# Three PSUM banks for the scores of exponentials, three for maxima in pieces of at most 512 columns, in a two-layer transformer kernel

## The chip, the cores and the metric

The kernel runs on one core of one Trainium2 chip. The time is the device time of one execution in microseconds; given are the median and the extremes of several executions. Engines are named as in the profile: PE multiplies matrices, DVE works on vectors, ACT computes functions such as the exponential, POOL is the general engine, SP issues transfers. All products land in PSUM, eight banks of 512 floats per partition.

## What is computed

Two blocks act on x of shape (4, 1024, 128). The first (linear attention, a squared-ReLU FFN that drives a spiking count) is not touched. The second is causal softmax attention with 16 heads of 8 and rotary positions, beside an FFN with FP4 rounding in blocks of 16:

```
scores = einsum("bthd,bshd->bhts", q, k) / sqrt(dh)
scores = scores + causal                      # -inf above the diagonal
weights = softmax(scores, axis=-1)
out = einsum("bhts,bshd->bthd", weights, v).reshape(b, seq, d) @ Wo
h = silu(fp4_linear(x, w_gate)) * fp4_linear(x, w_up)
ffn = fp4_linear(h, w_down)
```

## The kernel before

The first phase, up to about 310 us, is the first layer and the projections of the second. The second phase walks over 16 groups n, each four heads of one batch entry. For a group the kernel needs the row maxima of the scores and then the exponentials with the maximum subtracted. The scores are therefore computed twice.

**Maxima.** A unit u is one block of 128 query rows of one head: `UNITS[u] = (tb, j)`, with tb + 1 blocks of 128 key columns. There are 32 in a group: four each of 128, 256, 384, 512, 640, 768, 896 and 1024 columns, in this order (u = 0 to 31). `score_max` (L734) computes a unit on PE with one matmul per 512 columns; `row_max` (L1607) takes the maximum on DVE with one instruction (and a read of its accumulator), after adding the causal strip. Bank `max_bank(u)` of PA holds a unit: units up to 512 columns rotate over four banks, wider ones over two pairs. PE waits on `max_taken` until the unit whose banks it needs is taken. The maxima of group n + 1 are computed while group n is worked on; those of group 0 stand alone before it.

**Exponentials.** `STEPS` has 12 steps k per group, cut in `PIECES[k]` pieces, 38 pieces e (0 to 37) a group. `score` (L748) writes a piece into one of two banks of PB and waits for the exponential two before; ACT (L1137) takes it. `probs_v` (L768, matmuls L780), called "the product" below, multiplies the finished exponentials of two older steps by v; it stands at the second (or only) piece of each odd step.

**FFN.** Between the pieces PE works on one FFN tile: `gate_up` (L798) after pieces 0, 8, 12, `down` (L820) of the group before after piece 16, transposes after others. `after(e)` in `pe_group` is this list. DVE adds the result of `down` to x in `add_ffn` (L1661) at the start of step 5, and puts the steps of the FP4 rounding (`fp4_x`, `fp4_h`) between the maxima, two per unit; `norm_o` (L1615) scales an output at steps 8 and 10.

**Order.** Each engine's order is written out in the code: in `pe_group`, unit u stands behind the piece that `units_of` gives it. In the part of interest: units 16 to 19 behind pieces 12 to 14, `down` behind piece 16, unit 20 behind piece 18, 21 behind 20, 22 behind 22, the product at piece 24, unit 23 behind 26, 24 behind 28, 25 behind 30, 26 behind 31 with a product, 27 and 28 both behind 32, 29 behind 34, 30 behind 36, 31 behind 37 and then a product. DVE takes unit 20, four FP4 steps, unit 21, two steps, unit 22, one step, unit 23. POOL's `split_m` (L1277) splits the maxima into three bf16 parts once 16 units are taken.

**Last group.** Group 15 has no maxima to compute ahead. In their place `turn_heads` (L827), `take_heads` (L1668), `project_out` (L838) and `finish` (L1674) run the output projection of what is done; the banks 2 and 3 of PA alternate for `project_out`.

Of the kernel before, what the change touches and what calls it, by code (L numbers as in the profile page):

```python
# [92 lines left out]
def build(nc, x, wqkvT, wp0T, bp0, wdwc, bdwc, wfcT, wpfT, nscale, wq, wk, wv, wo, wgu, wd,  # L93
          ident_d, blockones_d, headsel_d, cossin_d, strip_d, out):
    ctx = ExitStack()
    with ctx:
# [124 lines left out]
        mx = w2([2, CT, HG])  # L221
        mres = w2([CT, HG])
# [97 lines left out]
        m_split = sem("m_split")  # L320
        m_turned = sem("m_turned")
# [93 lines left out]
        def max_bank(u):  # L415

            return u % 4 if u < 16 else 2 * (u % 2)
# [117 lines left out]
        def _(pe):  # L535
# [198 lines left out]
            def score_max(n, par, u):  # L734

                tb, j = UNITS[u]

                used = {0: -1, 1: -1, 2: 0, 3: 0, 16: 14, 17: 16}.get(u, u - 3 if u < 16 else u - 1)
                if not (isinstance(n, int) and n == 0 and used <= 0):
                    pe.wait_ge(max_taken, 32 * n + used)  # L740
                w = (tb + 1) * P
                for s0 in range(0, w, 512):
                    sw = min(512, w - s0)
                    last = mm(PA[:, max_bank(u) + s0 // 512, 0:sw], qst[par][0:KA, j, tb * P:(tb + 1) * P],  # L744
                              kst[par][0:KA, j, s0:s0 + sw], start=True, stop=True)
                last.then_inc(max_scored, 1)

            def score(n, par, k, p):  # L748

                c, s = STEPS[k]  # L750
                off, w, e = START[k], WIDTH[k], NP_ * n + BEFORE[k] + p
                if not (isinstance(e, int) and e < 2):
                    pe.wait_ge(exp_ready, e - 1)
                for h in range(HP[k]):
                    last = mm(PB[:, (BEFORE[k] + p) % 2, h * w:(h + 1) * w],  # L755
                              kst[par][0:KM, HP[k] * p + h, s * P:(s + 1) * P],
                              qst[par][0:KM, HP[k] * p + h, c * W + off:(c + 1) * W], start=True, stop=True)
                last.then_inc(scored, 1)
# [79 lines left out]
            def project_out(k):  # L838

                pe.wait_ge(oT_ready, k + 1)  # L840
                if k >= 2:
                    pe.wait_ge(xo_ready, 1 + k - 1)
                for i in range(CT):
                    last = mm(PA[:, 2 + k % 2, i * P:(i + 1) * P], oT[k % 2][:, i * P:(i + 1) * P], w_o[:, :],
                              start=True, stop=True)
                last.then_inc(wo_ready, 1)
# [9 lines left out]
            def pe_group(n, par, first, final):  # L856
# [46 lines left out]
                for k, (c, s) in enumerate(STEPS):  # L903
# [20 lines left out]
                    if final and OUT_STEP <= k < OUT_STEP + EARLY_OUT:  # L924
                        if k == OUT_STEP:
                            pe.wait_ge(max_taken, len(UNITS) * NG)
                        turn_heads(k - OUT_STEP)
# [17 lines left out]
        def _(act):  # L945
# [154 lines left out]
            def act_group(n, par, first, final):  # L1100
# [30 lines left out]
                for k, (c, s) in enumerate(STEPS):  # L1131
# [3 lines left out]
                    for p in range(PIECES[k]):  # L1135
                        act.wait_ge(scored, NP_ * n + BEFORE[k] + p + 1)
                        av(probs[k % SLOTS][:, hp * p:hp * (p + 1), off:W],  # L1137
                           PB[:, (BEFORE[k] + p) % 2, 0:hp * w].rearrange("p (h t) -> p h t", h=hp),
# [10 lines left out]
        def _(pool):  # L1149
# [127 lines left out]
            def split_m(n, c):  # L1277

                pool.wait_ge(max_taken, 32 * n + 16 * (c + 1))
# [78 lines left out]
        def _(dve):  # L1358
# [299 lines left out]
            for u in range(EARLY):  # L1658
                row_max(0, u)

# [13 lines left out]
            def finish(k):  # L1674
# [5 lines left out]
                v.tensor_tensor(xo[k % 2][:, :, :], PA[:, 2 + k % 2, :].rearrange("p (i c) -> p i c", i=CT),  # L1680
                                x_all[:, CT * k:CT * (k + 1), :], ALU.add).then_inc(xo_ready, 1)

            def dve_group(n, par, first, final):
                ix = ih = 0
                for k in range(NS):
# [11 lines left out]
                    for z in range(max(len(units), 2)):  # L1697
                        if z < len(units):
# [3 lines left out]
                            row_max(n + 1, u)  # L1702

# [58 lines left out]
```

## Time and profile before

| | |
|---|---|
| median of 3 executions | 947.85 us (946.84 to 947.9) |
| profiled execution | 949.35 us, its span 947.6 us |
| busy: PE, DVE, ACT, POOL | 767.7, 718.0, 494.2, 461.6 us |
| L1612, all row maxima (x512) | 378.0 us |
| L1137, exponentials in area (x512) | 284.8 us |
| L755, scores of exponentials (x768) | 216.6 us |
| L744, scores of maxima (x768) | 201.2 us |

The span runs from the first instruction to the last. A busy time is the time in which the engine had at least one instruction under way; time between is idle and is put down to what released the next instruction. The granted clock of PE is at its full level from about 345 us on.

### The profile page before, as it was taken

The numbers are of one execution on the slowest core, as the hardware profiler recorded it, in microseconds if no ns is written. First come the engines' busy times: TensorE is split into PE (matmuls) and PEld (weight loads), VectorE is DVE, ScalarE is ACT, GpSimd is POOL, SyncE is SP. The second block draws the span as 40 slices with busy tenths as digits, with TensorE's granted clock in tenths as the row PEclk, the third lists the DMA queues.
The fourth block names the chain that finished last, engine by engine and source line by source line (L and its number), as shares of the span: only waits on it lengthen the run. The fifth ranks groups of instructions, "written<-read, shape, count | busy, mean of one in ns | idle before, by whom it ended". The sixth has DMA issues, their size and how long they took to land.

```text
span 947.6 us, 14530 instructions
## 1 busy us (share of the span) xinstructions
PE 767.7 (81%) x4843; PEld 390.7 (41%) x4843; DVE 718.0 (76%) x1748; ACT 494.2 (52%) x996; POOL 461.6 (49%) x677
## 2 busy tenths in 40 slices
PE   2649768777752799898898998888999989889887
PEld 1437546454541133343433433434344334343354
DVE  5795896969732988778788787787877877878733
ACT  0333324325201066666666766766666667666663
POOL 5422373453627445545455446455554564555422
PEclk9889979979967589999999999999999999999999
DMA  6100011020131222021020220220201202200002
GB/s 199 33 1 1 1 34 34 1 68 0 34 67 54 47 35 35 2 35 26 10 35 6 31 36 2 34 33 4 35 16 21 36 1 35 35 2 1 2 24 67
DMA packets 26905, 27.79 MB, mean 29 GB/s; under 512 B 3024, under 2 KB 20304, under 8 KB 26704
## 3 DMA queue, kind: packets, MB, share of 16 engines
q1 hardware_dynamic: 26832, 26.87, 14.1%
q8 instruction: 39, 0.64, 0.3%
q14 instruction: 34, 0.28, 0.1%
HBM read 18.08 MB, written 8.39 MB: 28 GB/s over the span
## 4 chain that ended last, share of the span: by engine, by line
PE 54%; DVE 18%; ACT 15%; issue 10%; POOL 3%; DVEq 0%; ACTq 0%; POOLq 0%
PE PC L780 14%; PE PB L755 11%; ACT area L1137 8%; PE PA L744 8%; PE PD L804 4%; PE PD L823 3%; PE PA L625 2%; PE PA L633 2%; ACT area L1087 2%; DVE area L1510 2%; DVE area L1478 2%; DVE PA L1612 2%; PE PA L587 1%; ACT area L1116 1%; PE PD L815 1%
## 5 line engine op out<-in xcount | busy, mean ns | idle before, releaser
L1612 DVE CUSTOM_DVE_ANT_0 PA<-PA,strip 128x896 f32<-128x896 f32 (+7 forms) x512 | 378.0, 782 | 65.7 <-PE PA L744 61.6
L1137 ACT ACTIVATE area<-PB 128x512 f32<-128x512 f32 (+1 forms) x512 | 284.8, 587 | 155.3 <-PE PB L755 154.9
L755 PE MATMUL PB<-area 99*128 99x512 bf16 (+3 forms) x768 | 216.6, 331 | 51.4 <-ACT area L1137 28.8
L744 PE MATMUL PA<-area 96*128 96x512 bf16 (+3 forms) x768 | 201.2, 338 | 30.7 <-DVE area L1612 28.3
L755 PEld LDWEIGHTS PB<-area 99*128 99x128 bf16 x768 | 66.4, 97 | 179.2 <-ACT area L1137 103.3
L1324 POOL TENSOR_SCALAR_AFFINE_SELECT area<-area 128x256 f32<-128x256 f32 x160 | 64.5, 407 | 130.8 <-ACT area L1137 129.5
L780 PE MATMUL PC<-area 128*32 128x512 f32 (+2 forms) x1152 | 126.2, 541 | 0.0
L744 PEld LDWEIGHTS PA<-area 96*128 96x128 bf16 x768 | 70.9, 99 | 100.6 <-DVE area L1612 60.4
L1324 POOL TENSOR_SCALAR_AFFINE_SELECT cossin<-cossin 128x512 f32<-128x512 f32 (+1 forms) x64 | 44.2, 691 | 121.1 <-ACT cossin L1137 121.1
L561 PE MATMUL PC<-ident,area 128*128 128x128 f32 x128 | 22.8, 307 | 68.0 <-DVE area L1510 37.6
L1612 DVE DVE_READ_ACCUMULATOR2_ANT area<- 128x1 f32 x512 | 73.0, 143 | 0.0
L1137 ACT ACTIVATE cossin<-PB 128x384 f32<-128x384 f32 (+1 forms) x96 | 50.2, 526 | 43.1 <-PE PB L755 42.5
L1186 POOL TENSOR_TENSOR area<-area 128x1024 f32<-128x1024 f32 x8 | 20.0, 2501 | 79.8 <-ACT area L983 79.8
L780 PEld LDWEIGHTS PC<-area 128*32 128x32 f32 x1152 | 27.7, 108 | 56.4 <-issue 40.6
L561 PEld LDWEIGHTS PC<-ident,area 128*128 128x128 f32 x128 | 16.0, 155 | 78.6 <-issue 58.4
L804 PE MATMUL PD<-w_gu,area 128*128 128x512 f32 (+3 forms) x128 | 48.4, 480 | 0.0
L633 PE MATMUL PA<-area,ws 128*128 128x512 f32 x64 | 40.4, 768 | 5.5 <-ACT area L993 5.5
L1665 DVE TENSOR_TENSOR x_all<-PD,x_all 128x256 f32<-128x256 f32 x16 | 6.8, 424 | 44.5 <-PE PD L823 44.5
L966 ACT ACTIVATE area<-PB 128x512 f32<-128x512 f32 x32 | 18.8, 588 | 40.8 <-PE PB L598 40.7
L1201 POOL TENSOR_TENSOR area<-area 128x512 bf16<-128x512 f32 x16 | 20.5, 1302 | 32.4 <-ACT area L1008 32.4
L607 PE MATMUL PB<-w_pf,area 128*128 128x128 f32 x256 | 30.2, 276 | 6.9 <-ACT area L968 6.9
L1374 DVE TENSOR_REDUCE area<-area 128x16 f32<-128x256 f32 (+2 forms) x33 | 22.1, 671 | 16.7 <-POOL area L1272 16.2
(154 smaller groups left out, 1298.9 us busy)
## 6 DMA issues: line engine op xcount, KB each, us to landing
qparts<-area SPq DMA_DIRECT2D x24, 128.0 KB, 2.4
kparts<-area SPq DMA_DIRECT2D x24, 128.0 KB, 2.4
area<-qparts SPq DMA_DIRECT2D x16, 192.0 KB
area<-kparts SPq DMA_DIRECT2D x16, 192.0 KB
x_all<-in SPq DMA_DIRECT2D x4, 512.0 KB, 4.1
area<-qparts SPq DMA_DIRECT2D x16, 128.0 KB
area<-kparts SPq DMA_DIRECT2D x16, 128.0 KB
out<-area SPq DMA_DIRECT2D x8, 256.0 KB, 2.3
```

The source lines that it names most:

```text
L561: last = tr(PC[:, i * P:(i + 1) * P], tile(i), ident[:, :])
L607: last = mm(PB[:, 0, i * P:(i + 1) * P], h0[:, f, i * P:(i + 1) * P], w_pf[:, f, :], start=(f == 0), stop=(f == FB - 1))
L633: last = mm(PA[:, 2 * (1 - z) + n, :], ws[:, 2 * z + n, :], xaT[:, c * W:(c + 1) * W], start=True, stop=True)
L744: last = mm(PA[:, max_bank(u) + s0 // 512, 0:sw], qst[par][0:KA, j, tb * P:(tb + 1) * P], kst[par][0:KA, j, s0:s0 + sw], start=True, stop= ...
L755: last = mm(PB[:, (BEFORE[k] + p) % 2, h * w:(h + 1) * w], kst[par][0:KM, HP[k] * p + h, s * P:(s + 1) * P], qst[par][0:KM, HP[k] * p + h, ...
L780: last = mm(PC[32 * j:32 * j + 32, off:W], vg[par][:, s, j, :], probs[k % SLOTS][:, j, off:W], start=(s == 0), stop=(k in (FIRST1 - 1, NS ...
L804: last = mm(PD[:, a0 - f0:a1 - f0], xqT[:, i * P:(i + 1) * P], w_gu[:, a0 - i * 2 * I1:a1 - i * 2 * I1], start=True, stop=True)
L823: last = mm(PD[:, i * P:(i + 1) * P], hT[:, i, m, :], w_d[:, m, :], start=(m == 0), stop=(m == IB - 1))
L1137: av(probs[k % SLOTS][:, hp * p:hp * (p + 1), off:W], PB[:, (BEFORE[k] + p) % 2, 0:hp * w].rearrange("p (h t) -> p h t", h=hp), ACT.Exp).t ...
L1324: nc.gpsimd.affine_select(out=pr, in_=pr, pattern=[[0, HG // nm], [1, P]], compare_op=ALU.is_ge, fill=0.0, base=0, channel_multiplier=-1). ...
L1374: return v.tensor_reduce(amax, src, AX_X, ALU.max, apply_absolute_value=True)
L1612: v.tensor_tensor_reduce(scores, scores, strip[:, T - w:T], 1.0, -3.4e38, ALU.add, ALU.max, mx[:, tb // CT, tb % CT, j:j + 1]).then_inc(ma ...
```

## The change

`score` uses three banks: two of PB and bank 3 of PA (`score_bank`). It waits for the exponential three before. The maxima have banks 0 to 2 of PA. A unit wider than 512 columns becomes two pieces (`CHUNKS`, numbered through by `CHUNK0`, `NCK` = 48 a group), each with its own matmul, wait and count on `max_scored`, its own instruction on DVE and count on `max_taken`. PE waits until the piece three before is taken. The maxima of second pieces go to `mx2`, and once a group `join_m` joins them into `mx`; `split_m` of the second half waits for it. `add_ffn` stays at the start of step 5. `project_out` writes bank 2 of PA, only the last k writes PC, and each waits for the `finish` before it.

```
+        CHUNKS = [1 if tb < CT else 2 for tb, _ in UNITS]
+        CHUNK0 = [sum(CHUNKS[:u]) for u in range(len(UNITS) + 1)]
+        NCK = CHUNK0[len(UNITS)]
+        def score_bank(e):
+            return PA[:, 3, :] if e % 3 == 2 else PB[:, e % 3, :]
+        def out_bank(k):
+            return PC[:, :] if k == NK - 1 else PA[:, 2, :]
...
-                used = {0: -1, 1: -1, 2: 0, 3: 0, 16: 14, 17: 16}.get(u, u - 3 if u < 16 else u - 1)
-                if not (isinstance(n, int) and n == 0 and used <= 0):
-                    pe.wait_ge(max_taken, 32 * n + used)
-                for s0 in range(0, w, 512):
+                for z in range(CHUNKS[u]):
+                    ck, s0 = CHUNK0[u] + z, 512 * z
                     sw = min(512, w - s0)
-                    last = mm(PA[:, max_bank(u) + s0 // 512, 0:sw], qst[par][0:KA, j, tb * P:(tb + 1) * P],
-                              kst[par][0:KA, j, s0:s0 + sw], start=True, stop=True)
-                last.then_inc(max_scored, 1)
+                    if n > 0 or ck > 2:
+                        pe.wait_ge(max_taken, NCK * n + ck - 2)
+                    mm(PA[:, ck % 3, 0:sw], qst[par][0:KA, j, tb * P:(tb + 1) * P],
+                       kst[par][0:KA, j, s0:s0 + sw], start=True, stop=True).then_inc(max_scored, 1)
...
-                if not (isinstance(e, int) and e < 2):
-                    pe.wait_ge(exp_ready, e - 1)
+                if e > 2:
+                    pe.wait_ge(exp_ready, e - 2)
...
-                if k >= 2:
-                    pe.wait_ge(xo_ready, 1 + k - 1)
+                if 1 <= k < NK - 1:
+                    pe.wait_ge(xo_ready, 1 + k)
...
-                hold(dve, max_scored, 32 * n + u + 1)
-                scores = PA[:, :, :].rearrange("p a b -> p (a b)")[:, 512 * max_bank(u):512 * max_bank(u) + w]
-                v.tensor_tensor_reduce(scores, scores, strip[:, T - w:T], 1.0, -3.4e38, ALU.add, ALU.max,
-                                       mx[:, tb // CT, tb % CT, j:j + 1]).then_inc(max_taken, 1)
+                for z in range(CHUNKS[u]):
+                    ck, s0 = CHUNK0[u] + z, 512 * z
+                    sw = min(512, w - s0)
+                    m = (mx if z == 0 else mx2)[:, tb // CT, tb % CT, j:j + 1]
+                    dve.wait_ge(max_scored, NCK * n + ck + 1)
+                    scores = PA[:, ck % 3, 0:sw]
+                    v.tensor_tensor_reduce(scores, scores, strip[:, T - w + s0:T - w + s0 + sw], 1.0, -3.4e38, ALU.add,
+                                           ALU.max, m).then_inc(max_taken, 1)
+            def join_m(n):
+                dve.wait_ge(max_taken, NCK * (n + 1))
+                v.tensor_tensor(mx[:, 1, :, :], mx[:, 1, :, :], mx2[:, 1, :, :], ALU.max).then_inc(m_joined, 1)
```

PE, in a middle group, behind `down`: the scores of pieces 19 and 20 with unit 21, a transpose of the attention output, pieces 21 and 22 with unit 22, and then the product. Before:

```order
L755 MATMUL PB<-area 128x512 [waits exp_ready] x2
L744 MATMUL PA<-area 128x512 [waits max_taken]
L744 MATMUL PA<-area 128x256
L788 MATMUL PD<-ident,area 128x128 [waits oc_ready,x2_ready]
L788 MATMUL PD<-ident,area 128x128 x3
L755 MATMUL PB<-area 128x512 [waits exp_ready] x2
L744 MATMUL PA<-area 128x512 [waits max_taken]
L744 MATMUL PA<-area 128x256
L755 MATMUL PB<-area 128x384 [waits exp_ready] x2
L780 MATMUL PC<-area 32x512 [waits oc_ready,exp_ready]
```

Now (L764 is `score`, L754 `score_max`, L797 the transpose, L789 the product):

```order
L764 MATMUL PB<-area 128x512 [waits exp_ready] x2
L754 MATMUL PA<-area 128x512 [waits max_taken]
L754 MATMUL PA<-area 128x256 [waits max_taken]
L797 MATMUL PD<-ident,area 128x128 [waits oc_ready,x2_ready]
L797 MATMUL PD<-ident,area 128x128 x3
L764 MATMUL PA<-area 128x512 [waits exp_ready]
L764 MATMUL PB<-area 128x512 [waits exp_ready]
L754 MATMUL PA<-area 128x512 [waits max_taken]
L754 MATMUL PA<-area 128x256 [waits max_taken]
L764 MATMUL PB<-area 128x384 [waits exp_ready]
L764 MATMUL PA<-area 128x384 [waits exp_ready]
L789 MATMUL PC<-area 32x512 [waits oc_ready,exp_ready]
```

No instruction has changed places; the score bank rotates over PB, PB, PA, and the second matmul of each unit, which had no wait, has one of its own on `max_taken`, between which and the product only two scores stand.

DVE in the same place, directly behind the addition of the FFN: unit 20, four steps of the FP4 rounding, unit 21 and two steps more. Before:

```order
L1612 ISA PA,area<-PA,strip 128x768 [waits max_scored]
L1612 ISA area 128x1
L1649 SCALAR_TENSOR_TENSOR area<-area 128x704 [waits hq_ready,hgu_ready,tanh_ready]
L1374 TENSOR_REDUCE area<-area 128x44 [waits ffn_chain]
L1376 TENSOR_SCALAR area<-area 128x44 [waits ffn_chain]
L1378 RECIPROCAL area<-area 128x44 [waits ffn_chain]
L1612 ISA PA,area<-PA,strip 128x768 [waits max_scored]
L1612 ISA area 128x1
L1380 SCALAR_TENSOR_TENSOR area<-area 128x704 [waits ffn_chain]
L1384 TENSOR_SCALAR area<-area 128x704 [waits ffn_chain]
```

Now, from the second piece of unit 20 on (L1628 is `row_max`, L1670 and L1386 to L1396 the FP4 steps):

```order
L1628 ISA PA,area<-PA,strip 128x256 [waits max_scored]
L1628 ISA area 128x1
L1670 SCALAR_TENSOR_TENSOR area<-area 128x704 [waits hq_ready,hgu_ready,tanh_ready]
L1386 TENSOR_REDUCE area<-area 128x44 [waits ffn_chain]
L1388 TENSOR_SCALAR area<-area 128x44 [waits ffn_chain]
L1390 RECIPROCAL area<-area 128x44 [waits ffn_chain]
L1628 ISA PA,area<-PA,strip 128x512 [waits max_scored]
L1628 ISA area 128x1
L1628 ISA PA,area<-PA,strip 128x256 [waits max_scored]
L1628 ISA area 128x1
L1392 SCALAR_TENSOR_TENSOR area<-area 128x704 [waits ffn_chain]
L1396 TENSOR_SCALAR area<-area 128x704 [waits ffn_chain]
```

Each wide unit is now two instructions with a read each; the addition ahead of them and the FP4 steps stand where they stood.

PE at the end of the same group, from the scores of piece 32 with units 27 and 28 to those with unit 29. Before:

```order
L755 MATMUL PB<-area 128x256 [waits exp_ready]
L755 MATMUL PB<-area 128x256
L744 MATMUL PA<-area 128x512 [waits max_taken]
L744 MATMUL PA<-area 128x384
L744 MATMUL PA<-area 128x512 [waits max_taken]
L744 MATMUL PA<-area 128x512
L815 MATMUL PD<-ident,area 128x128 [waits hq_ready,ot_ready]
L815 MATMUL PD<-ident,area 128x128 x3
L755 MATMUL PB<-area 128x512 [waits exp_ready] x2
L744 MATMUL PA<-area 128x512 [waits max_taken]
L744 MATMUL PA<-area 128x512
```

Now:

```order
L764 MATMUL PB<-area 128x256 [waits exp_ready]
L764 MATMUL PB<-area 128x256
L754 MATMUL PA<-area 128x512 [waits max_taken]
L754 MATMUL PA<-area 128x384 [waits max_taken]
L754 MATMUL PA<-area 128x512 [waits max_taken] x2
L824 MATMUL PD<-ident,area 128x128 [waits hq_ready,ot_ready]
L824 MATMUL PD<-ident,area 128x128 x3
L764 MATMUL PA<-area 128x512 [waits exp_ready]
L764 MATMUL PB<-area 128x512 [waits exp_ready]
L754 MATMUL PA<-area 128x512 [waits max_taken] x2
```

Four matmuls under two waits have become four matmuls with a wait each.

## Rows read from the trace of the kernel before

**Rows 1.** Waits from 370 to 910 us: total, times, longest (us).

```profile
DVE PA L1612 <- PE PA L744: 55.7, 98, 1.2
...
DVE x_all L1665 <- PE PD L823: 33.0, 14, 2.4
...
PE PB L755 <- ACT area L1137: 25.9, 59, 0.6
...
PE PB L755 <- ACT cossin L1137: 9.9, 14, 0.7
```

**Rows 2.** Busy by window: length, PE, PEld, DVE, ACT, POOL, clock, DMA.

```profile
408.36:425.70 17.34, 15.89 (x123) 7.77 (x120) 12.73 (x48) 11.95 (x23) 8.65 (x18) 1.00 0.28 37
425.70:434.60 8.90, 7.57 (x46) 2.73 (x44) 8.29 (x17) 6.18 (x14) 3.09 (x7) 1.00 0.00 0
434.60:446.02 11.42, 10.49 (x73) 4.40 (x74) 9.75 (x20) 7.05 (x15) 8.23 (x9) 1.00 0.07 17
408.36:446.02 37.66, 33.95 (x240) 14.90 (x237) 30.77 (x83) 25.18 (x51) 19.97 (x34) 1.00 0.15 22
```

**Rows 3.** Timeline of DVE's maxima: start, duration, instruction.

```profile
410.31 0.33 DVE L1612 CUSTOM_DVE_ANT_0 PA<-PA,strip 128x128 f32<-128x128 f32 x1
...
410.55 0.47 DVE L1612 CUSTOM_DVE_ANT_0 PA<-PA,strip 128x256 f32<-128x256 f32 x1
...
421.77 0.14 DVE L1612 DVE_READ_ACCUMULATOR2_ANT area<- 128x1 f32 x1
...
443.86 1.27 DVE L1612 CUSTOM_DVE_ANT_0 PA<-PA,strip 128x1024 f32<-128x1024 f32 x1
...
445.04 1.27 DVE L1612 CUSTOM_DVE_ANT_0 PA<-PA,strip 128x1024 f32<-128x1024 f32 x1
```

**Rows 4.** Timeline of PE in one group, with the idle time before.

```profile
411.66 0.34 PE L755 MATMUL PB<-area 99*128 99x384 bf16 x1 [0.37 <-ACT area L1137]
...
421.97 0.45 PE L744 MATMUL PA<-area 96*128 96x512 bf16 x2 [0.49 <-DVE area L1612]
...
423.09 0.39 PE L755 MATMUL PB<-area 99*128 99x512 bf16 x1 [0.46 <-ACT area L1137]
...
428.89 0.49 PE L744 MATMUL PA<-area 96*128 96x512 bf16 x2
...
429.93 0.34 PE L755 MATMUL PB<-area 99*128 99x384 bf16 x1 [0.34 <-ACT area L1137]
430.19 1.92 PE L780 MATMUL PC<-area 128*32 128x512 f32 x16
...
434.75 0.39 PE L755 MATMUL PB<-area 99*128 99x512 bf16 x1 [0.71 <-ACT cossin L1137]
...
439.44 0.97 PE L744 MATMUL PA<-area 96*128 96x512 bf16 x4
...
442.93 0.39 PE L755 MATMUL PB<-area 99*128 99x512 bf16 x1 [0.59 <-ACT area L1137]
...
444.59 1.50 PE L780 MATMUL PC<-area 128*32 128x512 f32 x16
446.02 0.39 PE L755 MATMUL PB<-area 99*128 99x512 bf16 x1
```

**Rows 5.** Timeline of DVE in the same group.

```profile
425.84 0.42 DVE L1665 TENSOR_TENSOR x_all<-PD,x_all 128x256 f32<-128x256 f32 x1 [2.36 <-PE PD L823]
426.60 0.97 DVE L1612 CUSTOM_DVE_ANT_0 PA<-PA,strip 128x768 f32<-128x768 f32 x1 [0.34 <-PE PA L744]
...
427.48 0.89 DVE L1649 SCALAR_TENSOR_TENSOR area<-area 128x704 f32<-128x704 f32 x1
...
429.89 0.94 DVE L1612 CUSTOM_DVE_ANT_0 PA<-PA,strip 128x768 f32<-128x768 f32 x1
...
440.02 1.10 DVE L1612 CUSTOM_DVE_ANT_0 PA<-PA,strip 128x896 f32<-128x896 f32 x1 [1.00 <-PE PA L744]
```

**Rows 6.** Timeline of PE in the last group.

```profile
919.27 1.16 PE L844 MATMUL PA<-w_o,area 128*128 128x128 f32 x8 [0.20 <-DVE area L1672]
```

More of the change, by code:

```diff
@@ L221, in build @@
         mx = w2([2, CT, HG])
+        mx2 = w2([2, CT, HG])
         mres = w2([CT, HG])
@@ L320, in build @@
         m_split = sem("m_split")
+        m_joined = sem("m_joined")
         m_turned = sem("m_turned")
@@ L751, in score @@
                 off, w, e = START[k], WIDTH[k], NP_ * n + BEFORE[k] + p
-                if not (isinstance(e, int) and e < 2):
-                    pe.wait_ge(exp_ready, e - 1)
+                if e > 2:
+                    pe.wait_ge(exp_ready, e - 2)
                 for h in range(HP[k]):
-                    last = mm(PB[:, (BEFORE[k] + p) % 2, h * w:(h + 1) * w],
+                    last = mm(score_bank(e)[:, h * w:(h + 1) * w],
                               kst[par][0:KM, HP[k] * p + h, s * P:(s + 1) * P],
@@ L840, in project_out @@
                 pe.wait_ge(oT_ready, k + 1)
-                if k >= 2:
-                    pe.wait_ge(xo_ready, 1 + k - 1)
+                if 1 <= k < NK - 1:
+                    pe.wait_ge(xo_ready, 1 + k)
                 for i in range(CT):
-                    last = mm(PA[:, 2 + k % 2, i * P:(i + 1) * P], oT[k % 2][:, i * P:(i + 1) * P], w_o[:, :],
+                    last = mm(out_bank(k)[:, i * P:(i + 1) * P], oT[k % 2][:, i * P:(i + 1) * P], w_o[:, :],
                               start=True, stop=True)
@@ L925, in pe_group @@
                         if k == OUT_STEP:
-                            pe.wait_ge(max_taken, len(UNITS) * NG)
+                            pe.wait_ge(max_taken, NCK * NG)
                         turn_heads(k - OUT_STEP)
@@ L1137, in act_group @@
                         av(probs[k % SLOTS][:, hp * p:hp * (p + 1), off:W],
-                           PB[:, (BEFORE[k] + p) % 2, 0:hp * w].rearrange("p (h t) -> p h t", h=hp),
+                           score_bank(NP_ * n + BEFORE[k] + p)[:, 0:hp * w].rearrange("p (h t) -> p h t", h=hp),
                            ACT.Exp).then_inc(exp_ready, 1)
@@ L1277, in split_m @@
             def split_m(n, c):
-                pool.wait_ge(max_taken, 32 * n + 16 * (c + 1))
+                if c == 0:
+                    pool.wait_ge(max_taken, NCK * n + CHUNK0[16])
+                else:
+                    pool.wait_ge(m_joined, n + 1)
                 if n > 0:
@@ L1659, in _ @@
                 row_max(0, u)
+            join_m(0)
             def add_ffn(n):
@@ L1702, in dve_group @@
                             row_max(n + 1, u)
+                            if u == len(UNITS) - 1:
+                                join_m(n + 1)
                         for _ in range(2):
```

4 lines of the change are left out of this document (1 added, 3 removed).

## The prediction, made before the changed kernel ran

> **What bounds the kernel now.** I read the waits of the second phase first [rows 1], then what each engine does in one group of heads [rows 2], then the single instructions of that group [rows 3 to 5]. The second phase is sixteen groups that repeat: the first `score` of one group starts at 446.02 [rows 4], that of the group before at 408.36, where I cut the windows [rows 2], so a group takes 37.66 us. In it PE is busy 33.95 us, DVE 30.77 and ACT 25.18 [rows 2]. No engine is full. PE is idle 3.71 us, and most of that is visible as five waits for an exponential: 0.37, 0.46, 0.34, 0.71 and 0.59 us, 2.47 in all, beside one of 0.49 for a maximum [rows 4]. Over the phase PE waited 35.8 us for exponentials (the two rows of PE) [rows 1]. DVE waited longer, 55.7 us for scores of maxima and 33.0 us at the addition of the FFN [rows 1]; these cost nothing in themselves, they are the slack that a longer DVE program can eat.
>
> The group has three stretches, named by what stands at their ends [rows 2]. **A**, 408.36 to 425.70, ends with `down`: DVE busy 12.73 of 17.34, much slack. **B**, to 434.60: DVE 8.29 of 8.90. **C**, to 446.02: DVE 9.75 of 11.42. So slack on DVE lies in A, while B and C are nearly full on DVE. A mean over the group hides that, and the change must be priced by stretch.
>
> **The change, part by part.**
>
> *Cost of one more maximum instruction.* Back to back, a 128-column maximum takes 0.24 us from start to start (410.31 to 410.55) and a 1024-column one 1.18 (443.86 to 445.04) [rows 3]. The line through both is 0.134 us per 128 columns plus 0.11 per instruction: 0.65 for 512, 0.91 for 768, 1.04 for 896. The durations in the rows are longer than the starts are apart because the accumulator's read lies beside the next instruction, so adding up means would count it twice. Sixteen of the 32 units of a group are wider than 512 and are cut in two: 16 x 0.11 = 1.8 us. The Trainium skill (Vector Engine (DVE) Microarchitecture Reference, measured stream behaviour on trn2) gives about 75 ns per instruction after overlap for built-in operations, and the same 1.04 ns per column that the line shows; by it the sum would be 1.2 us. This is another operation, and the rows decide. `join_m` is no row of before. Below it is bounded by nothing, above by a whole 128-column maximum plus one 0.2 us handover, 0.44; it is a small operation waiting for the one before it, and I take 0.3. DVE's work grows from 30.77 to about 32.9 us a group: still under 37.66, and so not by itself the bound.
>
> *What is lost: distance between PE and DVE.* Before, PE may have two wide units open (four banks). After, it may have three pieces open, which is one and a half wide units; for narrow units three instead of four. A bank comes back to PE 0.20 us after DVE's instruction is done (accumulator read from 421.77, matmul at 421.97 [rows 3, 4]). A piece that PE starts can be taken about 0.4 us later (0.58 for a unit of two matmuls, 439.44 to 440.02, less 0.2 for the second [rows 4, 5]).
>
> *What is won: the third score bank.* The exponential that a score waits for is one older. ACT is busy only 25.18 of 37.66 [rows 2], so it can keep up; I let all five waits disappear, 2.47 us, as far as nothing else holds PE there.
>
> *A, walked with these numbers.* The 0.37 wait is gone, and PE enters the wide units of 640 about 0.5 us early. There the 19th unit's second piece must wait for the first piece of the 18th, which gives back the lead before the score at 423.09; this score then doesn't wait 0.46. `down` and the addition end 0.5 us early: **-0.5**.
>
> *B.* DVE adds (425.84), takes unit 20 (426.60), does four steps of the FP4 rounding from 427.48, and only then takes unit 21 at 429.89 [rows 5]. Before, PE issues unit 22 at 428.89 without waiting for that, since unit 20 is out of its banks, and reaches the product at 430.19 [rows 4]. After, the second piece of unit 22 needs the first piece of unit 21 done. With the lead of A that is 429.49 + 0.65 + 0.20 = 430.34. PE comes to this place about 0.6 us earlier than it did (A's lead, and a score that waits less), some 2 us too soon, and with it stands the queue behind: two scores, the product, two transposes. The two 384-column scores follow unwaited (about 0.11 for the piece, then 0.42), so the product starts at 430.87 instead of 430.19: **+0.7** against before, with A's lead spent. ACT, which has nothing to do without scores, starves meanwhile. Then the score of 434.75 saves its 0.71, but DVE is full and its second pieces (24, 25, 26) hold PE by turns; I reach the first `score` ahead of unit 27 at 0.35 late instead of 0.7.
>
> *C.* Unit 27 starts on DVE at 440.02 + 0.35 = 440.4. PE used to write units 27 and 28 in one go; now the second piece of 28 waits for the first of 27, 0.85 us, which eats the 0.59 saved at 442.93. Then DVE sets the pace: 27 in two pieces 1.16, 28 in two 1.30, `norm_o` 0.5, 29 in two 1.30, first piece of 30 0.65, bank back 0.20: at 445.46 PE may write the last piece of unit 31. Before, unit 31 is followed by the product at 444.59 and by the next group's score at 446.02 [rows 4]. From the last piece to the product I take 0.3 (an estimate: four matmuls of 512 columns take 0.97 from 439.44, so one lasts about 0.2 before the next, and a small gap), and from product to score it is 1.43: 447.2. So the group ends **1.15 us later**, 38.8 instead of 37.66. Here `join_m` is hidden by the product: DVE ends units and join about 0.3 before PE delivers the next group's first unit. If that cover were gone it would cost its 0.3.
>
> *The ends.* Fifteen such periods (group 0 to the start of group 15): 15 x 1.15 = 17.2. The maxima of group 0, taken alone ahead of it, are DVE's chain already: 16 x 0.11 = 1.8 less the gaps that PE leaves there now, +0.5. Group 15 takes no maxima, so there only the third score bank speaks: up to the 2.5 us of waits of one period, of which I let 1.5 through. Against it `project_out` now waits for the `finish` before it, since one bank serves all but the last; where it already waits for DVE (at 919.27) [rows 6] this adds one addition over 512 columns, about 0.6. Group 15: -0.9.
>
> *Sum*: 17.2 + 0.5 - 0.9 = 16.8 us. The profiled execution is 949.35 us (span 947.6, 1.75 around it); 966.1. It is 1.5 above the median of 947.85, so I expect a median of **964.5 us**, 1.8% slower.
>
> **The rivals.**
>
> *F, the score bank wins: faster.* Then PE's 2.47 us of waits go and the holds at units 22, 28 and 31 don't. For it: it is PE that runs 90% of the group, and DVE has 6.9 us of slack. Against it: the slack lies in A, the holds in B and C. If the holds cost half of what I walked (losses of 3.6 us a group against gains of 2.5 make +1.15; half of 3.6 is 1.8), a group ends 0.7 early: -10.5 for fifteen and -1 at the ends, 936. The point that decides is losses of 2.5 us a group, for instance DVE taking the first piece of unit 21 a microsecond earlier than at 429.5. The Trainium skill (Perfetto Trace Analysis, the section on matmuls) wants independent matmuls to rotate through different banks so that evacuation and matmuls overlap; taken for the scores alone it speaks for F, for the maxima, whose banks fall from four to three, against it. Chance 0.24.
>
> *S, each added instruction costs its full row.* If the accumulator's read (0.14) isn't hidden between pieces, each costs 0.25 instead of 0.11. About ten lie in B's end and C, where DVE sets the pace: 1.4 us more a group, 21 us, 985. Against it: in 410.31 to 410.55 the read is hidden. Chance 0.10.
>
> *N, gains and losses meet within 0.2%* (1.9 us, about what a measurement of this kernel can tell): 948. Chance 0.06. That the change does nothing is excluded, since every group's order and waits differ.
>
> **How the numbers follow.** My forecast, a loss of 0.3 to 1.7 us a group, has 0.60 (its own range 952 to 973); S 0.10, N 0.06, F 0.24. So slower 0.70, same 0.06, faster 0.24. The range reaches down into F, whose lower half it leaves out, to 941, and up to the middle of S, 982; the bounds of `join_m` (nothing to 0.44, at most 2 us in all) lie inside.
>
> **What would show it.** Right: the period of a group near 38.8; a PE wait of about 2 us for DVE between units 21 and 22, just ahead of the product; waits of 0.5 to 1 us at the pieces of 28 to 31; the waits of scores for exponentials nearly gone; ACT idler by the same amount per group; DVE busy about 32.9 a group; 512-column pieces 0.65 apart. Wrong: a DVE start-to-start far from 0.65, a `down` more than 1 us early (A won more), or no wait at unit 22, which would make F true. A wait of PE at `turn_m` for the split behind `join_m`, which I count as hidden (it has some 3 us), would add a loss that I haven't priced.

## The result, and the profile of the changed kernel

Slower, on the side that was forecast: 971.81 us median of 4 runs (968.56 to 975.21) against 947.75 (946.84 to 947.9, 4 runs), a ratio of 1.0256 with a 95% interval of 1.022 to 1.0293. The forecast was 964.5 with a range of 941 to 982. The profiled execution took 975.21 us, so 3.4 more than the median, over this span; the shares below it are those of the chain that ended last.

```profile
span 973.5 us, 15058 instructions
...
PE 49%; DVE 41%; issue 6%; POOL 3%; ACT 1%; DVEq 0%; POOLq 0%; ACTq 0%
```

The waits of the second phase, which answer to [rows 1]:

```profile
DVE PA L1628 <- PE PA L754: 58.7, 82, 2.4
PE PA L754 <- DVE area L1628: 55.5, 99, 1.9
...
DVE x_all L1687 <- PE PD L832: 27.1, 14, 1.9
```

The two rows in which PE waited for an exponential, 35.8 us together, are gone from this list. In their place PE waits 55.5 us for maxima, at most 1.9 at a time. Lines 744, 755, 780, 1612 and 1665 of before are 754, 764, 789, 1628 and 1687 here.

The busy times by window, as in [rows 2]: the group that starts at 454.04, the one before it, the three stretches of the former, and four short windows of the latter (columns: length, PE, PEld, DVE, ACT, POOL, granted clock, DMA share, GB/s).

```profile
454.04:492.51 38.47, 34.36 (x241) 14.69 (x237) 32.55 (x117) 24.62 (x51) 19.44 (x34) 1.00 0.15 23
413.89:454.04 40.15, 35.78 (x241) 15.04 (x237) 32.70 (x117) 24.66 (x51) 19.32 (x34) 0.96 0.13 21
454.04:471.00 16.96, 16.28 (x123) 7.75 (x120) 13.21 (x57) 11.85 (x23) 8.67 (x18) 1.00 0.27 35
471.00:480.00 9.00, 7.10 (x46) 2.62 (x45) 7.83 (x21) 5.26 (x13) 2.54 (x7) 1.00 0.01 2
480.00:492.51 12.51, 10.98 (x75) 4.31 (x72) 11.51 (x40) 7.51 (x17) 8.23 (x9) 1.00 0.09 22
433.00:436.00 3.00, 1.10 (x6) 0.33 (x5) 2.90 (x9) 1.81 (x5) 1.37 (x5) 1.00 0.00 0
436.00:438.00 2.00, 2.00 (x19) 0.42 (x16) 1.97 (x6) 0.87 (x2) 0.41 (x1) 0.81 0.00 0
438.00:440.00 2.00, 2.00 (x14) 0.60 (x6) 0.78 (x4) 0.00 (x0) 0.00 (x0) 0.50 0.00 0
440.00:442.00 2.00, 1.91 (x10) 0.75 (x9) 0.91 (x3) 1.40 (x4) 0.00 (x0) 0.83 0.00 0
```

There are two kinds of group. Seven of fifteen take 38.47 or a little more (to 38.74), seven take 40.01 to 40.23, by turns, and the first takes 39.11. They do the same work. In the long kind the granted clock is 0.50 for a few microseconds: TensorE at 1.2 GHz instead of 2.4. It falls within about 2 us after PE stood idle, as PE's timeline shows. The first two rows below are of the long group, the rest of the 38.47 one; to lay the latter beside [rows 4], subtract 45.68.

```profile
435.73 0.28 PE L754 MATMUL PA<-area 96*128 96x256 bf16 x1 [1.90 <-DVE area L1628]
...
436.26 2.73 PE L789 MATMUL PC<-area 128*32 128x512 f32 x16
...
470.83 0.38 PE L764 MATMUL PA<-area 99*128 99x512 bf16 x1
...
475.88 0.28 PE L754 MATMUL PA<-area 96*128 96x256 bf16 x1 [1.90 <-DVE area L1628]
...
476.42 1.92 PE L789 MATMUL PC<-area 128*32 128x512 f32 x16
...
485.31 0.76 PE L754 MATMUL PA<-area 96*128 96x512 bf16 x3
486.55 0.39 PE L754 MATMUL PA<-area 96*128 96x512 bf16 x1 [0.47 <-DVE area L1628]
...
489.46 0.39 PE L754 MATMUL PA<-area 96*128 96x512 bf16 x1 [0.51 <-DVE area L1628]
...
492.51 0.39 PE L764 MATMUL PA<-area 99*128 99x512 bf16 x1
...
942.20 1.13 PE L853 MATMUL PA<-w_o,area 128*128 128x128 f32 x8 [1.37 <-DVE area L1702]
```

The wait of 1.90 ahead of the product is in both. Behind it the same product of 16 matmuls takes 1.92 us at full clock and 2.73 in the group whose clock falls. DVE in the 38.47 group, answering to [rows 3, 5]:

```profile
471.03 0.42 DVE L1687 TENSOR_TENSOR x_all<-PD,x_all 128x256 f32<-128x256 f32 x1 [1.93 <-PE PD L832]
471.68 0.70 DVE L1628 CUSTOM_DVE_ANT_0 PA<-PA,strip 128x512 f32<-128x512 f32 x1 [0.23 <-PE PA L754]
...
472.68 0.89 DVE L1670 SCALAR_TENSOR_TENSOR area<-area 128x704 f32<-128x704 f32 x1
...
475.08 0.67 DVE L1628 CUSTOM_DVE_ANT_0 PA<-PA,strip 128x512 f32<-128x512 f32 x1
...
485.73 0.70 DVE L1628 CUSTOM_DVE_ANT_0 PA<-PA,strip 128x512 f32<-128x512 f32 x1 [0.93 <-PE PA L754]
...
489.26 0.73 DVE L1628 CUSTOM_DVE_ANT_0 PA<-PA,strip 128x512 f32<-128x512 f32 x1
...
489.91 0.73 DVE L1628 CUSTOM_DVE_ANT_0 PA<-PA,strip 128x512 f32<-128x512 f32 x1
...
492.68 0.17 DVE L1634 TENSOR_TENSOR area<-area 128x16 f32<-128x16 f32 x1
...
493.10 0.30 DVE L1628 CUSTOM_DVE_ANT_0 PA<-PA,strip 128x128 f32<-128x128 f32 x1 [0.25 <-PE PA L754]
```

**Where 25.9 us of span went** (973.5 against 947.6):

| part | change, us | from |
|---|---|---|
| fifteen groups, if all had taken 38.47 | +13.0 | 15 x 38.47 = 577.05, against 564.05 before (first scores of groups 0 and 15 at 333.91 and 897.96) |
| the clock, and what else the longer groups take | +12.4 | measured 589.46 (336.30 to 925.76), less 577.05 |
| last group | -1.9 | 47.74, against 49.64 |
| start of group 0 | +2.4 | 336.3, against 333.9 |

### The profile page after: what moved, and what is told of

Same layout as the page of the kernel before. It is cut to its first block, busy times and chain, and to the rows that moved or that the text cites. A ratio compares the mean times of both kernels' runs of the same rounds, so it can differ in the third digit from the quotient of the medians.

```text
span 973.5 us, 15058 instructions
## 1 busy us (share of the span) xinstructions
PE 785.2 (81%) x4843; PEld 391.1 (40%) x4843; DVE 747.3 (77%) x2276; ACT 484.9 (50%) x996; POOL 454.6 (47%) x677
## 4 chain that ended last, share of the span: by engine, by line
PE 49%; DVE 41%; issue 6%; POOL 3%; ACT 1%; DVEq 0%; POOLq 0%; ACTq 0%
DVE PA L1628 18%; PE PC L789 15%; PE PA L754 8%; PE PB L764 5%; PE PD L813 3%; PE PA L764 3%; PE PD L832 3%; PE PA L635 3%; DVE area L1628 2%; DVE area L1490 2%; DVE area L1522 2%; DVE area L1386 2%; PE PA L643 2%; PE PA L597 1%; DVE area L1670 1%
## 5 line engine op out<-in xcount | busy, mean ns | idle before, releaser
L1628 DVE CUSTOM_DVE_ANT_0 PA<-PA,strip 128x512 f32<-128x512 f32 (+3 forms) x768 | 405.6, 588 | 68.5 <-PE PA L754 68.4
L754 PE MATMUL PA<-area 96*128 96x512 bf16 (+3 forms) x768 | 235.0, 340 | 84.6 <-DVE area L1628 79.0
L1146 ACT ACTIVATE area<-PB 128x512 f32<-128x512 f32 (+1 forms) x342 | 192.8, 588 | 107.9 <-PE PB L764 107.9
L754 PEld LDWEIGHTS PA<-area 96*128 96x128 bf16 x768 | 74.8, 98 | 222.3 <-DVE area L1628 195.1
L764 PE MATMUL PB<-area 99*128 99x512 bf16 (+3 forms) x514 | 144.5, 329 | 1.0 <-ACT area L1146 0.9
L789 PE MATMUL PC<-area 128*32 128x512 f32 (+2 forms) x1152 | 135.6, 576 | 0.0
L1146 ACT ACTIVATE area<-PA 128x512 f32<-128x512 f32 (+1 forms) x170 | 100.0, 588 | 53.7 <-PE PA L764 53.5
L1628 DVE DVE_READ_ACCUMULATOR2_ANT area<- 128x1 f32 x768 | 109.1, 142 | 0.0
L764 PE MATMUL PA<-area 99*128 99x512 bf16 (+3 forms) x254 | 75.4, 330 | 0.1
L764 PEld LDWEIGHTS PB<-area 99*128 99x128 bf16 x514 | 46.7, 98 | 57.6 <-issue 24.9
L1146 ACT ACTIVATE cossin<-PB 128x512 f32<-128x512 f32 (+1 forms) x64 | 33.1, 525 | 45.6 <-PE PB L764 44.2
L789 PEld LDWEIGHTS PC<-area 128*32 128x32 f32 x1152 | 28.6, 111 | 57.6 <-issue 40.3
```

What stands on the lines that cost most here:

```text
L754: mm(PA[:, ck % 3, 0:sw], qst[par][0:KA, j, tb * P:(tb + 1) * P], kst[par][0:KA, j, s0:s0 + sw], start=True, stop=True).then_inc(max_score ...
L764: last = mm(score_bank(e)[:, h * w:(h + 1) * w], kst[par][0:KM, HP[k] * p + h, s * P:(s + 1) * P], qst[par][0:KM, HP[k] * p + h, c * W + o ...
L789: last = mm(PC[32 * j:32 * j + 32, off:W], vg[par][:, s, j, :], probs[k % SLOTS][:, j, off:W], start=(s == 0), stop=(k in (FIRST1 - 1, NS ...
L1146: av(probs[k % SLOTS][:, hp * p:hp * (p + 1), off:W], score_bank(NP_ * n + BEFORE[k] + p)[:, 0:hp * w].rearrange("p (h t) -> p h t", h=hp) ...
L1628: v.tensor_tensor_reduce(scores, scores, strip[:, T - w + s0:T - w + s0 + sw], 1.0, -3.4e38, ALU.add, ALU.max, m).then_inc(max_taken, 1)
```

## The experiments

Each starts from the changed kernel unless it says otherwise. Its ratio is to the kernel before, run on the same chip. Periods are read from the first score of one group to that of the next.

**1. Only two banks for scores again, the third left empty.** Maxima stay in pieces over three banks.

```diff
-            return PA[:, 3, :] if e % 3 == 2 else PB[:, e % 3, :]
+            return PB[:, e % 2, :]
...
-                if e > 2:
-                    pe.wait_ge(exp_ready, e - 2)
+                if e > 1:
+                    pe.wait_ge(exp_ready, e - 1)
```

> The change with its third score bank taken back: scores on the two banks of PB with the old wait, the maxima still in pieces over three banks. Theory (lookahead of the maxima decides, the score bank gives about 0.5 us a group in stretch A only): a group takes 38.5 + 0.5 = 39.0 us, but PE comes later to the hold at the second piece of unit 22, so the hold is near 1.3 us instead of 1.9; if a hold that short no longer lowers the granted clock, the alternate groups of 40.1 us disappear and the time is about 967; if it still does, 979. Rival 1 (the score bank is worth all its waits, 2.5 us a group): 1008. Rival 2 (it is worth nothing because DVE sets the pace throughout): the period stays at 38.5 / 40.1 and the time at 972.

Measured 989.31 us, ratio 1.0407 (1.0384 to 1.043). Two groups and PE's timeline near unit 22:

```profile
409.46:448.95 39.49, 34.78 (x240) 14.96 (x237) 32.68 (x116) 25.20 (x51) 19.43 (x34) 1.00 0.14 22
488.45:529.54 41.09, 36.37 (x240) 15.22 (x237) 32.68 (x116) 25.26 (x51) 19.43 (x34) 0.96 0.13 21
```

```profile
431.79 0.28 PE L754 MATMUL PA<-area 96*128 96x256 bf16 x1 [1.41 <-DVE area L1628]
...
436.89 0.39 PE L764 MATMUL PB<-area 99*128 99x512 bf16 x1 [0.71 <-ACT cossin L1146]
```

The waits for exponentials are back (this row's 0.71 is the same as in [rows 4]), and a group at full clock is 39.49 instead of 38.47. The third score bank is worth 1.0 us a group here, twice what was expected. The hold at unit 22 is 1.41 or 1.42 in every group instead of 1.90, and behind it the clock still falls in eight of the fourteen groups that follow the first: a window two microseconds long inside the second group shown, from 512, has 0.50. The shorter hold didn't spare the clock.

**2. The pieces alone.** As 1, and maxima over four banks, `project_out` over two as before; of the change only the cut of wide units is left.

```diff
-                    if n > 0 or ck > 2:
-                        pe.wait_ge(max_taken, NCK * n + ck - 2)
-                    mm(PA[:, ck % 3, 0:sw], ...
+                    if n > 0 or ck > 3:
+                        pe.wait_ge(max_taken, NCK * n + ck - 3)
+                    mm(PA[:, ck % 4, 0:sw], ...
```

> The cut alone: maxima in pieces of at most 512 columns with a join, but over four banks (four pieces open, two whole wide units as before), scores on two banks and the output banks as before. Theory (an added instruction costs 0.11 us on DVE and only where DVE sets the pace, stretches B and C): a group takes 0.5 us more than 37.66, no wait of PE at unit 22, full clock: 947.8 + 8 = 956. Rival 1 (the cut costs its full rows, 0.25 us each): 1.2 us a group or more, 966 and up. Rival 2 (the cut costs nothing, it hides in DVE's slack or its finer waits win): 948.

Measured 948.18 us (10 runs), ratio 0.999 (0.9972 to 1.0008), and this group:

```profile
405.56:443.20 37.64, 34.02 (x241) 15.02 (x237) 32.48 (x118) 25.20 (x51) 20.00 (x34) 1.00 0.15 23
```

DVE does 1.7 us more in it than in [rows 2] (32.48 against 30.77) and the period is the same to 0.02. So the sixteen added instructions and `join_m` are free as long as PE may run four pieces ahead. What costs is the fourth bank taken from the maxima: in the middle groups experiment 1 differs from this one by that bank alone, and takes 39.49 against 37.64, 1.85 us more at full clock. The third score bank gives 1.02 of it back.

**3. PE given useless work in the hold.** Eight score matmuls more, whose output nobody reads, just ahead of the wait for unit 22's second piece.

```diff
+                    if u == 22 and z == 1 and e1:
+                        pe.wait_ge(exp_ready, e1 - 2)
+                        for _ in range(8):
+                            mm(score_bank(e1)[:, 0:512], ...
```

> The changed kernel with eight more matmuls of 512 columns for PE in each group, put just before the second piece of unit 22, where PE waits 1.9 us for DVE; they write the bank of the next score, which that score overwrites, so nothing of them is used. PE has about 1.7 us more work a group. Theory (every second group loses 1.6 us because the granted clock falls after PE's idle time there): the clock stays at 1.0 in the second phase, all groups take 38.5 us, and the time falls by about 11 us to 961 although work was added. Rival (the alternation of 38.5 and 40.1 us has another cause, a transfer or the phase of the score banks): still alternating, 972 or more.

Measured 962.8 us, ratio 1.0125 (1.0095 to 1.0155): 9 us less than the changed kernel (1.3% less by the two ratios), with more work. The added matmuls on PE, and a group:

```profile
428.88 1.90 PE L755 MATMUL PB<-area 96*128 96x512 bf16 x8
```

```profile
409.06:447.53 38.47, 36.13 (x248) 15.40 (x245) 32.55 (x117) 24.62 (x51) 19.43 (x34) 1.00 0.14 22
```

DVE, ACT and the length of this group are those of the changed kernel's short one. The clock is 1.00 and the long kind of group is gone (38.47, some 38.72): groups 0 to 14 take 577.85 us instead of 589.46. This separates the two parts of the loss: the hold itself is still there, only filled, and what has gone is the fall of the clock after it.

**4. The FP4 steps handed out later,** so that DVE takes unit 21 sooner and unit 22's second piece isn't held.

```diff
+        H_BY = {5: (1, 1), 6: (3, 5), 7: (7, 7), 8: (7, 7), 9: (7, 7, 7), ...
...
-                            elif k >= HV_STEP and ih <= H_STEPS:
+                            elif k >= HV_STEP and ih <= H_STEPS and (final or ih < H_BY[k][z]):
```

> The changed kernel with DVE's FP4 steps of the hidden tile moved: one instead of four between units 20 and 21, then two behind each of units 21, 22 and 23. DVE's work is the same. Theory: the first piece of unit 21 is taken about 1.5 us earlier, PE's wait before the second piece of unit 22 falls from 1.9 to about 0.5 us, the clock no longer falls; DVE still sets the pace of B and C, so the period falls only to about 38.3: 958. Rival 1 (the hold itself is what costs, not the pace of DVE behind it): the period falls by 1.4 us to 37.1, 938. Rival 2 (another hold, at unit 23 or at the FFN's own chain, takes its place): 970 or more.

Measured 997.16 us, ratio 1.0482 (1.0458 to 1.0506), a period of 41.0, where 958 us was expected. First PE, then DVE and POOL at the same place:

```profile
558.42 0.28 PE L755 MATMUL PA<-area 96*128 96x256 bf16 x1 [0.32 <-DVE area L1629]
...
567.04 0.34 PE L755 MATMUL PA<-area 96*128 96x384 bf16 x1 [2.44 <-DVE area L1629]
```

```profile
564.61 1.70 DVE L1644 TENSOR_TENSOR o_all<-area 128x128 f32<-128x128 f32 x1
```

```profile
564.50 1.67 POOL L1322 TENSOR_TENSOR area<-area 128x704 f32<-128x704 f32 x1 [0.47 <-DVE area L1399]
```

The hold at unit 22 did shrink, to 0.32. But a new one of 2.44 stands three units later, because `norm_o`, which takes 0.29 us elsewhere, took 1.70 there. It lies beside POOL's first operation on the rounded values, which now falls on the same time, since it waits for the last step. It ends 0.14 us after POOL's instruction does. The clock falls behind this hold too (0.75 and 0.68 in the windows 567 to 570 and 570 to 573), in each of the fourteen groups behind the first.

**5. The steps late, but in larger portions.**

```diff
-        H_BY = {5: (1, 1), 6: (3, 5), 7: (7, 7), ...
+        H_BY = {5: (1, 1), 6: (5, 7), 7: (7, 7), ...
```

> As the run with later FP4 steps, but ended in time: one step between units 20 and 21, four behind 21, two behind 22, none behind 23, so that POOL's end of the rounding starts ahead of norm_o as in the changed kernel. In the run before, norm_o on DVE lay beside POOL's 704-column addition and took 1.70 us instead of 0.29, and PE then waited 2.44 us at unit 25. Theory: without that overlap the wait at unit 22 is near 0.3 us, none above 1 us takes its place, the clock stays up, the period is 38.3 and the time 958. Rival (any later FP4 step only moves the hold to units 23 to 25, because DVE's total between the addition and the end of the group is unchanged): a wait of 1.5 us or more somewhere in 23 to 26 and 970 or more.

Measured 994.51 us, ratio 1.0477 (1.043 to 1.0523). The loop around hands out at most two steps a unit, so DVE's order was in effect that of experiment 4, and the same 1.70 and 2.44 are in its trace. It repeats 4 and tells nothing of its own idea.

**6. Experiment 4 with `norm_o` moved ahead,** behind unit 22, where POOL isn't at that work.

```diff
-                    if k == 8 and not first:
+                    if k == (8 if final else 7) and not first:
                         norm_o(n - 1, 1)
```

> Exactly the run with later FP4 steps (997 us), with norm_o of the group before moved from behind unit 23 to behind unit 22, so that it no longer lies beside POOL's 704-column addition. Theory (DVE's norm_o and POOL's addition hold each other off): norm_o is back at 0.3 us, the wait at unit 25 falls by about 1.4 us, the clock no longer falls, and the 41.0 us period becomes 38.3 to 38.6: about 960. Rival (norm_o is long because of what it reads or because it waits for something else): it stays at 1.7 us, 995.

Measured 947.7 us (10 runs), ratio 0.9968 (0.9942 to 0.9995), about 49 us less than 4 for one instruction's place. The 32 `norm_o` have 292 ns at the median and 294 at most, where in 4 the longest has 1709. The group:

```profile
411.40:448.96 37.56, 34.30 (x240) 14.72 (x237) 32.44 (x116) 24.62 (x51) 19.46 (x34) 1.00 0.14 21
```

The collision was the cause of 4's loss. The expected 960 was too cautious. In the groups behind the first PE's longest wait is 0.64 us, and their clock is 1.00.

**7. Two FP4 steps ahead of the addition.** DVE waits there for `down` anyway, 1.93 us in the changed kernel's group.

```diff
+                    if k == 5 and not final:
+                        for ih in range(2):
+                            fp4_h(n, ih, final)
+                        ih = 2
                     if k == 5 and not first:
                         add_ffn(n - 1)
```

(with the table of experiment 4 set to `5: (4, 4), 6: (6, 7)`, and 7 from there on.)

> The changed kernel with the first two FP4 steps of the hidden tile ahead of the addition, in the 1.9 us in which DVE waits for the FFN's product, two between units 20 and 21, two behind 21, one behind 22. DVE does the same work, but 1.8 us of it moves from the full stretch B into the slack at the end of A. Theory (DVE sets the pace from the addition to the end of the group): the wait at unit 22 shrinks to 0.2 us, the clock stays up, the period falls by 1.5 us to 37.0, and the time is 938: faster than the kernel before. Rival 1 (PE's program and ACT bound the group at about 37.6 whatever DVE does): 948. Rival 2 (the two steps make the addition late, PE's transposes wait for it): 965 or more.

Measured **935.44 us** (933.46 to 940.19), ratio 0.9857 (0.9818 to 0.9896): faster than the changed kernel, and 1.4% faster than the one before. The group, DVE's addition, and PE at unit 22:

```profile
406.46:443.37 36.91, 34.45 (x241) 14.70 (x237) 32.63 (x116) 24.54 (x51) 18.61 (x34) 1.00 0.15 23
```

```profile
423.44 0.42 DVE L1688 TENSOR_TENSOR x_all<-PD,x_all 128x256 f32<-128x256 f32 x1 [0.27 <-PE PD L833]
...
425.65 0.67 DVE L1629 CUSTOM_DVE_ANT_0 PA<-PA,strip 128x512 f32<-128x512 f32 x1
```

```profile
426.01 0.72 PE L755 MATMUL PA<-area 96*128 96x512 bf16 x2
...
427.03 1.92 PE L790 MATMUL PC<-area 128*32 128x512 f32 x16
```

DVE does the same work as in the changed kernel (32.63), but 1.77 us of it inside a wait of which 0.27 is left. Unit 22's two pieces go out in one row with no wait, and the product follows. DVE takes unit 21 at 425.65, 19.19 into its group, where in the changed kernel it is 21.04 (475.08 less 454.04).

**8. The same move in the kernel before.**

> The kernel before with the same move of the FP4 steps ahead of the addition. Theory (there PE's waits for exponentials bound the group, DVE's order only matters where three pieces are the limit): the period stays within 0.2 us of 37.66, 945 to 949. Rival (the move is worth its 1.5 us in either kernel, the banks have nothing to do with it): 925.

Measured 950.61 us (10 runs), ratio 1.0004 (0.9982 to 1.0025), period 37.66. The order alone is worth nothing there: with four banks for maxima PE was not held at unit 22, its five waits were for exponentials.

**9. Experiment 7 with two score banks** (both edits of 1).

> The faster order (two FP4 steps ahead of the addition, maxima in pieces over three banks) with the third score bank taken back. Its period with the third score bank is 36.66 or 36.91 us. In the changed kernel's own order the score bank was worth 1.02 us a full-clock group (39.49 against 38.47). Theory (with DVE's holds gone PE's waits for exponentials come back as the limit, as in the kernel before): period 37.7, 948 to 951, no better than before. Rival (in this order the gain comes from DVE's order and the pieces, not from the score bank): period 36.9, 936 to 939.

Measured 961.42 us, ratio 1.0161 (1.0097 to 1.0224). Group, and two of the four waits for exponentials that are back:

```profile
409.00:447.46 38.46, 34.82 (x240) 15.06 (x236) 32.78 (x116) 25.19 (x51) 18.67 (x34) 1.00 0.13 19
```

```profile
435.40 0.39 PE L765 MATMUL PB<-area 99*128 99x512 bf16 x1 [0.71 <-ACT cossin L1147]
...
444.26 0.39 PE L765 MATMUL PB<-area 99*128 99x512 bf16 x1 [0.59 <-ACT area L1147]
```

The third score bank is worth 1.55 us a group in this order (38.46 against 36.91; the 36.66 of other groups of experiment 7 has a shorter `norm_o`, see the last section), and the period is 38.46 where 37.7 had been expected. What makes it 0.8 longer than in the kernel before, whose waits for exponentials are no shorter, was not set apart. So 7 isn't the new order's gain alone: without the bank it would be slower than before.

**10. Four steps ahead of the addition instead of two** (`range(4)`, `ih = 4`).

> The faster order with four FP4 steps ahead of the addition instead of two (0.6 us more DVE work ahead of it, none between units 20 and 21). DVE waited 1.9 us there and two steps fill 1.85, so now the addition comes about 0.6 us late. Theory (DVE sets the pace from the addition on, and its work is the same): what the addition loses the later units win back, period within 0.15 us of 36.8, 933 to 938. Rival 1 (unit 20 and PE's transposes behind the addition are late and stay late): period 37.2 or more, 941. Rival 2 (the rest of the holds at unit 21 and 22 was still costing): period 36.4, 930.

Measured 937.18 us, ratio 0.9872 (0.9836 to 0.9908), periods 36.66 to 36.92. The same as 7 within its interval.

All of it by period at full clock:

| banks for maxima / scores | order of the steps | period, us |
|---|---|---|
| 4 / 2, uncut (before) | old | 37.66 |
| 4 / 2, uncut | two ahead (8) | 37.66 |
| 4 / 2, in pieces | old (2) | 37.64 |
| 3 / 2 | old (1) | 39.49, or 41.1 with fallen clock |
| 3 / 3 (the change) | old | 38.47, or 40.1 with fallen clock |
| 3 / 3 | later, `norm_o` moved (6) | 37.57 |
| 3 / 2 | two ahead (9) | 38.46 |
| 3 / 3 | two or four ahead (7, 10) | 36.66 to 36.92 |

## Why the prediction was right, and where it was wrong

**The side and the mechanism held.** A lookahead of three pieces makes PE wait at the second piece of unit 22 for the first of unit 21, which DVE takes only behind four FP4 steps. Predicted was a wait of some 2 us, measured 1.90. The product behind it was to start at 430.87 by the clock of [rows 4]; it did at 476.42 - 45.68 = 430.74. That this hold belongs to the old order of the steps is shown by experiment 7, in which it is gone.

**Stretch A held.** The first score behind `down` came at 470.83 - 45.68 = 425.15. In the trace of before the same score stands at 425.63, so the lead is 0.48 (predicted 0.5).

```profile
425.63 0.60 PE L755 MATMUL PB<-area 99*128 99x512 bf16 x2
```

**The cost of an instruction held.** 489.26 to 489.91 is 0.65 from start to start, and DVE's work is 32.55 a group (32.9 predicted). `join_m` takes 0.17 at 492.68, where DVE waits anyway for the unit of 493.10: hidden, as walked. Experiment 2 says what the working left in doubt: with four banks nothing of these 1.8 us reaches the end.

**The start of stretch C was walked too late.** DVE takes unit 27 at 485.73 - 45.68 = 440.05, not at 440.4. Half of this is the tail of B: PE begins the unit at 485.31 - 45.68 = 439.63, 0.19 behind the 439.44 of [rows 4] and not 0.35. The other half is that the working kept the whole unit's 0.58 from PE's start to DVE's, whereas a first piece needs one matmul and came 0.42 behind it, as its own section on distance says. From unit 27 to the end of the group the walk was right: 6.78 us, 6.8 predicted. But with DVE earlier unit 28's second piece waited 0.47, not 0.85; the later ones 0.51 and about 0.25. The group ends at 492.51 - 45.68 = 446.83 instead of 447.2, so it costs 0.81 at full clock where 1.15 was predicted. Against the group starts of before, fifteen of them make 13.0 instead of 17.2.

**The step that failed is the hold's price.** The working charged the hold by its length and by nothing afterwards: PE's work was taken to last as long behind it as before. The granted clock of [rows 2] is 1.00 in every stretch, and the working took that as a constant, whereas those rows are of a PE whose longest wait in the group is 0.71. About every second group has the clock at 0.50 for a while and is 1.5 to 1.8 us longer. With what else the longer groups take this is 12.4 us over the phase, nearly half of the whole loss, and no term of the sum had it. Experiment 3 shows it as a cause apart: with the hold filled the same fifteen groups take 11.6 us less and the time is 962.8.

**Thus the number was near in part by luck, since errors cancel:** the periods 4.2 us too dear, the last group 1.0 too dear (-1.9 instead of -0.9), the clock 12.4 too cheap. The start of group 0 came 2.4 later instead of 0.5, which makes up the 9.1 between 16.8 and 25.9; across the kernels of this study it lies between 329 and 337, so I don't ascribe it to the change. In the last group the new wait of `project_out` for the `finish` before it is there, 1.37 at 942.20 and more than the 0.6 counted for it, and the last group is shorter all the same.

**The third score bank removed the waits that were forecast.** All waits of scores for exponentials were taken as gone, and in the middle groups PE's are gone. To the end of a group this is worth less than the 2.47 us of waits: 1.0 in the old order and 1.55 in the new one. What stands in the way in their place is argued, not shown.

**The rivals.** *F* named its own condition: DVE taking unit 21 a microsecond earlier. In the changed kernel that was not met. Experiment 7 makes it true, with unit 21 taken 1.85 earlier, and the kernel becomes faster than before. That its 935.44 meets F's 936 is luck: F's number was half of the walked holds, not worked out for this order. *S* is out: a piece costs 0.65 start to start, the accumulator's read is hidden, and experiment 2 costs nothing. *N* did not occur. Of the signs named, waits of 0.5 to 1 us at the pieces of 28 to 31 came smaller, at 0.24 to 0.51.

## What to carry to other kernels

Count a lookahead in the pieces that the slower engine releases, not in banks, and find in the timeline what stands on that engine ahead of the piece that must come free; a bank moved from one rotation to another pays only once that place is cleared. A stall of the matmul engine can cost more than its length, so look at the granted clock behind each stall that a change makes, not only ahead of it. Vector work that can be moved belongs in a wait that the vector engine has anyway (1.93 us at the addition), and after every move look at what it now lies beside on GpSimd.

## What the hardware showed that was not expected

**The clock fell behind stalls of 1.41 to 2.44 us** in groups in which PE is busy nine tenths of the time, the stall included (34.36 of 38.47). In the long group, 1.90 idle up to 435.73 is followed by clocks of 0.81, 0.50 and 0.83 in the three windows of 2 us from 436 on, and a product of 2.73 instead of 1.92. Filling the idle time with matmuls that nobody needs kept it at 1.00 and the kernel was 9 us faster. The Trainium skill (Perfetto Trace Analysis, Matmul Optimizations) asks for back-to-back matmuls because the matmul engine's power follows its use; the rows agree in that the low level follows idle time. **Left open:** why it falls in some groups only. Behind the first group, it fell in seven of fourteen groups with a hold of 1.90, in eight of fourteen with one of 1.41 (experiment 1), and in all fourteen with one of 2.44 (experiment 4). The wait of 1.37 in the changed kernel's last group was not followed by a fall (1.00 over the group). No run here sets this apart.

**DVE stood beside POOL.** `norm_o` reads two tiles of SBUF and took 1.70 us instead of 0.29 when it began 0.11 behind a POOL instruction of 1.67. The Trainium skill (SBUF — State Buffer, SBUF: two separate sides) states that a DVE instruction with two SBUF inputs and a GpSimd instruction that reads SBUF share one port pair, which whoever starts first holds for its whole instruction; the trace agrees, since `norm_o` ends 0.14 behind POOL's.

A small form of it is in experiment 7, whose groups are of two kinds, 36.66 and 36.91. In the seven groups behind the first that take 36.91 or a little more, `norm_o` takes 0.54; in the other seven it takes 0.29, and POOL's masking instruction, which starts at the same time to 0.01 us, takes 0.56 instead of 0.41. One of the two is held, and the group is 0.25 us longer when it is DVE's:

```profile
431.60 0.54 DVE L1644 TENSOR_TENSOR o_all<-area 128x128 f32<-128x128 f32 x1
...
468.52 0.29 DVE L1644 TENSOR_TENSOR o_all<-area 128x128 f32<-128x128 f32 x1
```

```profile
431.60 0.41 POOL L1337 TENSOR_SCALAR_AFFINE_SELECT cossin<-cossin 128x256 f32<-128x256 f32 x1 [2.91 <-ACT cossin L1147]
...
468.52 0.56 POOL L1337 TENSOR_SCALAR_AFFINE_SELECT cossin<-cossin 128x256 f32<-128x256 f32 x1 [2.91 <-ACT cossin L1147]
```

In experiment 9 `norm_o` takes 0.54 in all fourteen.

Moving the addition itself was not tried; only the steps ahead of it were moved.
